# A new order of the same operations on all engines of a delta-rule attention and mixture-of-experts kernel

## What was changed

The same operations are issued in another order on TensorE, VectorE, ScalarE, GpSimd and the DMA queue, with unchanged operands. Where an eviction used to hold back what follows it on VectorE, waits that stage C's order now gives are added for the steps without a stage C (the first three), on VectorE in kq_update and on TensorE in level. The rest of TensorE's list, left out below, moves the stage D products behind level 4, turn_v behind level 6, and turn_og, turn_k and both halves of project_out to the end.

```diff
@@ -287,13 +287,14 @@
                     sp.wait_ge(s["low_in"], 16 * NCH * (iB + 1))
                     sp.sem_inc(s["sp_go"], 1)
 
+                if B:
+                    next_params()
                 if D:
                     blocks_from_pool()
                     diagonals_back()
                 if B:
                     low_levels_out()
                     blocks_to_pool()
-                    next_params()
 
             supersteps(sp, lambda bn: None, step)
             sp.wait_ge(s["x_mm"], HIGH * NHEAD)
@@ -446,58 +447,57 @@
 
                 if D:
                     eliminate(iD, 10)
+                if B:
+                    kl_update(0)
+                if D:
                     eliminate(iD, 11)
                     eliminate(iD, 12)
-                if B:
-                    kl_update(0)
-                if D:
                     eliminate(iD, 13)
                     eliminate(iD, 14)
                 if B:
                     kl_update(1)
                     kl_update(2)
+                if A:
+                    softplus_low()
+                if B:
+                    kl_update(3)
+                if A:
+                    softplus_high()
+                if B:
                     identities(iB)
-                if A:
-                    softplus_low()
-                if B:
-                    kl_update(3)
-                if A:
-                    softplus_high()
-                if B:
                     kl_update(4)
                 if A:
                     totals(1)
                     totals(2)
                     totals(3)
+                if B:
+                    kl_update(5)
+                if A:
                     totals(4)
                     totals(5)
                     totals(6)
-                if B:
-                    kl_update(5)
-                if A:
                     totals(7)
-                if C:
-                    norms()
                 if B:
                     eliminate(iB, 0)
                     eliminate(iB, 1)
+                if C:
+                    norms()
+                if B:
+                    eliminate(iB, 2)
+                if A:
+                    q_times_k()
+                if B:
                     kl_update(6)
-                    eliminate(iB, 2)
                     eliminate(iB, 3)
                     eliminate(iB, 4)
-                next_batch()
-                if B:
                     eliminate(iB, 5)
-                if A:
-                    q_times_k()
-                if B:
                     eliminate(iB, 6)
                     eliminate(iB, 7)
                     eliminate(iB, 8)
+                    eliminate(iB, 9)
+                next_batch()
                 if A:
                     inverse_norms()
-                if B:
-                    eliminate(iB, 9)
 
             rstd_of("bn_var", "bn_rs", 0)
             supersteps(pool, lambda bn: None, step)
...
@@ -679,8 +679,8 @@
                     w_evict(1)
                 if A:
                     softplus_exp()
+                    softplus_ln()
                     tap0(2, "v_mm")
-                    softplus_ln()
                 if C:
                     w_evict(2)
                 if D:
@@ -690,30 +690,30 @@
                 if D:
                     tt16_evict()
                     x_evict(4)
+                if A:
+                    decay()
+                    silu(0)
+                    silu(1)
                 if C:
                     w_evict(3)
                 if A:
-                    decay()
-                if C:
-                    output_squares()
+                    square(0)
+                    square(1)
                 if D:
                     x_evict(5)
                     tt_evict(4)
-                if A:
-                    silu(0)
-                    silu(1)
+                if C:
+                    output_squares()
                 if B:
                     turned_v()
-                if A:
-                    square(0)
-                    square(1)
                 if D:
                     tt_evict(5)
                     x_evict(6)
+                if A:
+                    silu(2)
                 if C:
                     turned_og()
                 if A:
-                    silu(2)
                     gate()
                 if B:
                     turned_k()
...
@@ -815,6 +815,8 @@
                     w = 1 << l
                     m = SEQ // (2 * w)
                     dve.wait_ge(s["kq_ready"], (LEVELS + 1) * iB + l + 1)
+                    if not C:
+                        dve.wait_ge(s["lvl_mm"], LEVELS * iB + l + 1)
                     if l == 0:
                         dve.wait_ge(s["tot_done"], iB + 1)
                     totl = tot_view(pB, l).rearrange("p (m two) -> p m two", two=2)[:, :, 0:1]
@@ -963,25 +965,22 @@
                     elif nb is not None:
                         ln_scale(nb, "bn_rs", "xn_ok", "xnT_mm")
 
-                if B:
+                if C:
+                    s_update(0)
+                if B:
+                    kq_update(0)
                     l_evict(0)
                     qk_evict(0)
-                if C:
-                    s_update(0)
-                if B:
-                    kq_update(0)
-                if C:
-                    residual(1)
                 if A:
                     conv(0, 1)
                     conv(0, 2)
+                if C:
+                    residual(1)
+                if A:
                     conv(0, 3)
                     conv(1, 1)
                 if B:
                     l_evict(1)
-                if A:
-                    conv(1, 2)
-                if B:
                     qk_evict(1)
                     kq_update(1)
                 if A:
@@ -992,65 +991,62 @@
                     softplus_rest()
                 if B:
                     l_evict(2)
+                if C:
+                    residual(2)
+                if B:
+                    kq_update(2)
                     qk_evict(2)
-                if C:
-                    residual(2)
-                if B:
-                    kq_update(2)
-                if A:
+                if A:
+                    conv(1, 2)
                     conv(1, 3)
+                if B:
+                    l_evict(3)
+                    qk_evict(3)
+                    kq_update(3)
+                if A:
                     softplus_max()
-                if B:
-                    l_evict(3)
+                    conv(2, 1)
                 if C:
                     s_update(2)
                 if B:
-                    qk_evict(3)
-                if C:
-                    residual(3)
-                if B:
-                    kq_update(3)
-                if A:
-                    conv(2, 1)
+                    l_evict(4)
+                    kq_update(4)
+                    qk_evict(4)
+                if A:
                     conv(2, 2)
-                if B:
-                    l_evict(4)
-                    qk_evict(4)
                 if D:
                     t_update(4)
-                if B:
-                    kq_update(4)
-                if A:
-                    conv(2, 3)
+                if C:
+                    residual(3)
                 if B:
                     l_evict(5)
-                if C:
-                    output_moments()
-                if B:
                     qk_evict(5)
                     kq_update(5)
+                if A:
+                    kq_init(1)
+                    conv(2, 3)
+                if B:
+                    l_evict(6)
+                    kq_update(6)
                 if D:
                     t_update(5)
+                if A:
+                    kq_init(0)
+                if C:
+                    output_moments()
+                if B:
+                    qk_evict(6)
                 if C:
                     outputs()
-                next_batch()
-                if B:
-                    l_evict(6)
-                    kq_update(6)
-                if A:
-                    kq_init(1)
-                    kq_init(0)
                 if D:
                     t_update(6)
-                if C:
-                    residual_stream(0)
-                if B:
-                    qk_evict(6)
-                if C:
-                    residual_stream(1)
+                next_batch()
                 if A:
                     scales()
                     diagonal()
+                if C:
+                    residual_stream(0)
+                    residual_stream(1)
 
             dve.wait_ge(s["x_in"], 16)
             ln_moments(0, "bn_st", "bn_mv", "bn_var")
@@ -1281,6 +1277,9 @@
                     if l == 1:
                         pe.wait_ge(s["kcopy"], iB + 1)
                     after(pe, s["qk_ev"], LEVELS * iB + l)
+                    if not C:
```

(170 more changed lines are left out.)

## The computation

```python
x = x + attn(layernorm(x))          # x: (16, 512, 256), 8 heads of 128
x = x + ffn(layernorm(x))           # 8 experts, top 2, and a shared one; inner width 128
# attn
q = scale**2 * rmsn(silu(conv4(x @ Wq.T)))      # k and v in the same manner, v without rmsn
g = -exp(A_log) * softplus(x @ Wfa.T @ Wfb.T + dt_bias)
beta = sigmoid(x @ Wb.T)
def step(S, inputs):                # 512 steps for each batch and head
    S = S * exp(g_t)[..., None]
    kv = einsum('bhd,bhdv->bhv', k_t, S)
    delta = b_t[..., None] * (v_t - kv)
    S = S + k_t[..., None] * delta[:, :, None, :]
    return S, einsum('bhd,bhdv->bhv', q_t, S)
out = rmsn(out) * o_norm_w * sigmoid(x @ Wga.T @ Wgb.T)
out = out @ Wo.T
```

## Baseline

| | before |
|---|---|
| median of 3 runs | 5540.53 us (5537.44 to 5543.22) |
| the profiled execution | 5522.0 us, span 5520.3 us |
| TensorE busy | 5037.7 us (91%) |
| VectorE busy | 4053.8 us (73%) |
| ScalarE busy | 3239.1 us (59%) |
| GpSimd busy | 2928.3 us (53%) |
| kq_update on VectorE (L822), 768 in one group | 717.4 us, 934 ns each |
| kl_update on GpSimd (L376), 768 in one group | 501.0 us, 652 ns each |
| level products on TensorE (L1290), idle before them | 235.5 us, of it 219.9 us for kq_update |
| DMA, mean | 31 GB/s |

### Profiler output for the unedited kernel

How to read it: one execution, slowest core, us unless ns; L and a number is a source line. 1 busy time by engine, 2 the same in 40 slices (tenths; PEclk the granted TensorE clock), 3 DMA queues, 4 the chain that set the end, 5 groups by cost and what they waited for, 6 DMA issues and landing times.

```text
span 5520.3 us, 115265 instructions
## 1 busy us (share of the span) xinstructions
PE 5037.7 (91%) x30720; PEld 4050.5 (73%) x30720; DVE 4053.8 (73%) x9025; ACT 3239.1 (59%) x6960; POOL 2928.3 (53%) x6466
## 2 busy tenths in 40 slices
PE   3999999999999999999999999999999998999999
PEld 2778787778787778777777777777777787555555
DVE  3778787878787878878787777778787885455555
ACT  2666666667666766666666666666666664111111
POOL 2666666666566666666666666666666664000000
PEclk9999999999999999999999999999999998999999
DMA  2111111111111111111111111111111110000000
GB/s 86 34 34 34 29 34 33 34 35 34 31 34 33 34 33 34 35 34 35 30 33 32 34 34 35 34 35 30 33 33 35 32 34 20 34 9 11 11 11 12
DMA packets 214216, 173.70 MB, mean 31 GB/s; under 512 B 146432, under 2 KB 164096, under 8 KB 213376
## 3 DMA queue, kind: packets, MB, share of 16 engines
q1 hardware_dynamic: 213504, 165.49, 10.3%
HBM read 119.03 MB, written 46.40 MB: 30 GB/s over the span
## 4 chain that ended last, share of the span: by engine, by line
PE 58%; issue 20%; POOL 14%; DVE 5%; POOLq 1%; ACT 1%; DVEq 0%; DMA 0%; SPq 0%; ACTq 0%
PE bank L1290 11%; PE bank L1499 9%; PE bank L1203 8%; POOL mul L394 5%; PE bank L1509 4%; PE bank L1312 4%; POOL rm L398 4%; PE bank L1258 4%; DVE kq L822 3%; POOL tot L411 3%; PE bank L1271 2%; PE bank L1338 2%; PE bank L1217 2%; POOL kl L376 1%; PE bank L1179 1%
## 5 line engine op out<-in xcount | busy, mean ns | idle before, releaser
L376 POOL TENSOR_TENSOR kl<-kl,tot 128x256 f32<-128x256 f32 x768 | 501.0, 652 | 1219.2 <-PE bank L1290 1041.4
L1290 PE MATMUL bank<-kq,kl 128*128 128x128 f32 x6144 | 920.5, 296 | 235.5 <-DVE kq L822 219.9
L1290 PEld LDWEIGHTS bank<-kq,kl 128*128 128x128 f32 x6144 | 796.1, 202 | 300.1 <-issue 250.4
L1203 PE MATMUL bank<-xT,par 128*128 128x512 f32 x1536 | 781.1, 605 | 0.8 <-ACT gaT L524 0.8
L822 DVE TENSOR_TENSOR kq<-kq,tot 128x512 f32<-128x512 f32 x768 | 717.4, 934 | 0.0
L394 POOL TENSOR_TENSOR mul<-pm,rm 32x15 f32<-32x15 f32 (+7 forms) x1920 | 602.8, 314 | 133.2 <-issue 35.0
L398 POOL TENSOR_TENSOR rm<-rm,mul 32x15 f32<-32x15 f32 (+7 forms) x1920 | 589.9, 307 | 151.0
L806 DVE COPY_PREDICATED lx<-mask,bank 128x256 f32<-128x256 uint32 x512 | 297.2, 581 | 269.3 <-PE bank L1290 268.8
L832 DVE COPY_PREDICATED AT<-mask,bank 128x256 f32<-128x256 uint32 x896 | 466.9, 521 | 0.0
L356 POOL TENSOR_TENSOR rstd<-rstd,minus_half 128x4 f32<-128x4 f32 x32 | 32.2, 1007 | 739.7 <-DVE rstd L770 738.1
L1312 PE MATMUL bank<-T,lx 128*128 128x64 f32 x3072 | 400.0, 274 | 5.3 <-issue 0.6
(11 more groups left out here) (171 smaller groups left out, 12957.1 us busy)
## 6 DMA issues: line engine op xcount, KB each, us to landing
par<-params_dram SPq DMA_DIRECT2D x128, 519.0 KB, 3.4
blocks_out<-lx SPq DMA_DIRECT2D x128, 256.0 KB, 2.0
lx<-blocks_in SPq DMA_DIRECT2D x128, 256.0 KB, 2.7
xall<-x_dram SPq DMA_DIRECT2D x16, 512.0 KB, 3.8
pm<-blocks_out SPq DMA_DIRECT2D x512, 8.0 KB
blocks_in<-rm SPq DMA_DIRECT2D x512, 8.0 KB
out_dram<-xall SPq DMA_DIRECT2D x16, 512.0 KB, 2.9
lx<-ffn_dram SPq DMA_DIRECT2D x1, 3456.0 KB, 10.8
```

The source lines that it names most:

```text
L376: pool.tensor_tensor(halves(kl[:, :], w)[:, :, 0, :], src, totr.broadcast_to([P, SEQ // (2 * w), w]), ALU.mult).then_inc(s["kl_ready"], 1)
L1203: ins = pe.matmul(bank[t][:, :], par[p][:, at:at + P], chunk(xT, kt, SEQ), start=kt == 0, stop=kt == KT - 1)
L1290: ins = pe.matmul(dst[:, :, n], chunk(left, n), right[:, :, n, :, 1, :], start=True, stop=True)
```

## Timing with the edit

New time over old: 0.9664, so faster.

The changed kernel takes 5352.31 us (5351.34 to 5353.68, 4 runs) against 5538.98 us for the kernel before (5532.76 to 5543.22, 4 runs) in the same job: ratio 0.9664, 95% interval 0.9647 to 0.9681, 187 us faster. That is 12 us above the 5340 us forecast and inside the range of 5180 to 5560 us.

A forecast was written before the change was run, and what follows sets the result against it. TensorE was taken to set the pace (92% busy). Wait of 1.7 us plus half-speed loss of 1.4 us a step, by 128, gave about 400 us at most; half, 200 us, was counted: 5340 us, between 5180 and 5560.

The forecast's parts named there:

- the repeated stall behind level 2: Once a head step, TensorE idles 1.67 us for VectorE's kq scaling, slowed by GpSimd's subtraction; 219.9 us over the run.
- the update finished before the subtraction starts: Behind level 2: the kq update ends before GpSimd's subtraction, which then lies beside evictions and convolutions that read PSUM.
- 1.7 us a step of waiting: TensorE's wait for the kq update behind level 2, counted as winnable in each of 128 steps.
- 1.4 us for half speed: Work TensorE loses per step of some 35 us by running at half speed for 8% of it, after such gaps.
- 400 us at most: Upper limit of the gain: 3.1 us a step (wait plus half speed) by 128.
- half of its 400 us: Share expected to come back as new waits in the new order, leaving a counted gain of 200 us.
- The outputs come last: End of the step's new order: named as a source of new waits, with no size of its own.
- The late maximum of the softplus: softplus_max now stands behind level 3, delaying the decay, the SiLUs and the totals; no size of its own.
- a moved projection, a moved convolution, an earlier logarithm and GpSimd's subtraction close behind its kl update: Value projection and conv(1, 2) leave level 2's way; logarithm precedes v's tap 0; subtraction follows kl update; not sized separately.
- The other side: Strongest way to slower: kq update still meets the subtraction, stall stays, second gap added; 5670 us; chance of slower 0.22.
- a second gap: In the slower case, the later decay adds a gap of about 1 us a step, 130 us.

## Review

### Why the prediction was right, and where it was not

**The main cause.** One exchange on VectorE makes the kernel faster: behind level 2, the residual of stage C and the scaling of kq now stand ahead of the second PSUM eviction. The scaling used to come while GpSimd was at products that read SBUF, was held until a 1.25 us subtraction was over, and took 2.06 us in place of 0.7. TensorE then idled 1.67 us in each head step, and in the step shown its next matmuls ran at half speed, 1.2 in place of 2.4 GHz (2.05 us for eight, against 1.13, at a granted clock of 0.50 from 2535.6 to 2538.0 us). With this exchange alone on the kernel before, the time falls from 5527.76 to 5200.17 us (ratio 0.9396, 0.9374 to 0.9418); with it undone in the changed kernel the time is 5487.58 us, 39 us below that job's kernel before, where the nearest kernel with the exchange (the changed one with one copy on GpSimd put back) is 177 us below it.

The stretch of the slow matmuls in the kernel before, with the granted clock as its third number from the end:

```profile
2535.60:2538.00 2.40, 2.31 (x11) 2.34 (x12) 1.27 (x3) 0.45 (x2) 0.17 (x1) 0.50 0.00 0
```

**The stall named from the rows.** The prediction took the repeated stall behind level 2 as what could be won and counted above all on the exchange to end it. That held. It named only the subtraction as what holds the update; the update came 0.31 us into the copy of the identity blocks on GpSimd, which stood ahead of the subtraction, and was held by both. The mean kq update fell from 934 to 708 ns and TensorE's wait for it from 219.9 to 51.2 us.

**How it ends.** The prediction had the update finished before the subtraction starts. In the changed kernel it has only started, 0.22 us ahead of the subtraction, and the subtraction waits in its place (mean 1575 ns, before 1252). No wait of TensorE shows a cost of that, and GpSimd is busy for 56% of the span.

**The wait and the clock.** The prediction added 1.7 us a step of waiting and 1.4 us for half speed, 400 us at most. The exchange alone gave 328 us; in the two profiles, 311 us apart, it is 180 us of idle and 130 us of busy time, so 1.4 and 1.0 us for each of 128 heads. Both terms were too large. The wait behind level 2 does not vanish: it falls from 219.9 to 77.8 us (72.0 of it for the eviction that now stands behind the update, 0.55 us a step), which is 1.1 us a step, and 0.3 us more comes from the residual, which the prediction did not count. The clock gives back 1.0 us where 1.4 was counted; the granted clock rose from 0.957 to 0.984. The half speed is also not in every step of the kernel before. Of 108 steps read between 600 and 4500 us, all with a wait of about 1.67 us, the eight matmuls behind it took over 1.9 us in 25, between 1.2 and 1.9 in 35 and 1.13 to 1.2 in 48; with the exchange alone they took 1.13 us in all of the 110 steps read. The Trainium skill, "TensorE: Matmul & The Clock Gate", section "HAM oscillation — how this bites in real kernels", describes a TensorE that idles in each round of a loop and starts the next at half clock; the trace before agrees in those 25 steps (as 1.67 us idle, then 2.05 us for matmuls of 1.13) and not in the 48.

**What comes back.** The prediction gave back half of its 400 us to the rest of the order. The rest does cost: the exchange alone is at 0.9396 of the time before and the whole change at 0.9664, which is about 150 us (140 between the two profiled executions). The reason was half right. "The outputs come last" shows as 72.2 us in which TensorE's output projection waits for the eviction right ahead of it. The late maximum of the softplus shows on GpSimd (its second subtraction waits 201.9 us for it, and 0.1 us in the kernel before), but no wait of TensorE's is put down to it; instead there are 25.3 us for the eviction inside the triangular products, and 51.2 us for the kq update ahead of level 2 where the exchange alone has 5.8. TensorE's idle time is 68 us more than with the exchange alone and its busy time 72 us more. The latter is for the most part not slower matmuls: busy time counts neighbours that overlap once, and taken one by one (count times mean, over all groups) the matmuls take 9814 us in the changed kernel and 9794 with the exchange alone, at granted clocks of 0.985 and 0.984. So by this profile they overlap less in TensorE's new order; which of the other moves costs it was not tried.

**What was credited and not needed.** The prediction also counted on a moved projection, a moved convolution, an earlier logarithm and GpSimd's subtraction close behind its kl update. None of them is needed for the gain: the exchange alone, without any, is within noise the fastest kernel measured (5200.17 us; 5206.33 with the identity blocks' copy moved too). In the changed kernel the place of that copy changes nothing either (5349.38 us with it put back; 5352.31 us as it is, in another job).

**The other side.** The prediction's way to a slower kernel was that the update still meets the subtraction, the stall stays, and a second gap comes: 5670 us. It came near in form, not in size: with the exchange undone in the changed kernel the update is held again, and the time is 5487.58 us, 39 us faster than before. Its profile has 28 us more idle time than the kernel before and 59 us less busy time: TensorE waits 1.23 us behind level 2 in place of 1.67, other waits of the new order more than use that up, and the granted clock stays at 0.985. No second gap of a microsecond in each step appeared.

So that the total came within 12 us is in part luck: the gain of the exchange was put 72 us too high (328, thought to be at most 400) and what the rest gives back 50 us too high (150, thought to be 200), and the two errors cancel.

### What to carry to other kernels

Where VectorE has an operation with two SBUF inputs beside products of GpSimd that read SBUF, look at who starts first at each meeting, and put the operation on the critical path ahead by moving something that reads PSUM behind it. A few tenths of a microsecond decide who pays: here the update started 0.22 us ahead of the subtraction and took 0.69 us, or 0.09 us behind its start and took 1.72. With the exchange alone a convolution and a scaling on VectorE that read PSUM ran beside that subtraction and took their usual 0.74 us each. Try such a move alone before a new order of everything: here it was worth 328 us, and the new order around it took about 150 us back. Lists that were made to fit each other could not be exchanged one at a time here: GpSimd's alone cost 349 us, all but GpSimd's 523 us.

### What the runs showed of the hardware that was not expected

The side that is held waits for the whole instruction: in both of these traces held updates end 0.55 us after the subtraction does (2505.91 to 2506.46 with the eviction first; 2534.90 to 2535.45 in the kernel before). At a hand-over the trace before is odd. The update came 0.31 us into the identities (2533.08 to 2533.68), and yet the subtraction, at 2533.65, went first:

```profile
2533.08 0.60 POOL L383 TENSOR_TENSOR rm<-eye 32x256 f32<-32x256 f32 x1
...
2533.39 2.06 DVE L822 TENSOR_TENSOR kq<-kq,tot 128x512 f32<-128x512 f32 x1
```

With the swap alone the update came 0.06 us ahead of the end of the kl update (2526.81 against 2526.87) and 0.01 us ahead of the next product, and won. What decides between the two when both wait is left open by these runs.

A TensorE wait of 1.23 us a step, in the changed kernel with the eviction put first again, left the granted clock at 0.985, where the kernel before with 1.67 us is at 0.957. TensorE's busy time in that run is 4978.5 us, in the changed kernel 4979.8 us. So all 58 us of busy time that the whole change saves are there without the exchange, and in the changed kernel the exchange pays in idle time alone (510.3 us without it, 370.4 with it). On the old lists it paid in both. Idle time in sum does not set the clock: the kernel before has less of it (482.6 us) at the lower clock. The wait of 0.49 us for the residual, which lies right ahead of the one of 1.67 us in the kernel before, is absent in the changed lists; whether it is what lowers the clock was not tried.
